# State-space projections as one run of 16 pieces, with the C and B copies ahead of the sigmoids

## The edit

The two rounds become one run of 16 pieces in straight-line code; the waits at the end of a round go with them, and every wait counts pieces from 0 to 15. In ScalarE's list `take_bc` (lag 3) now stands before `gates` (lag 2), and in TensorE's list `project_b` (lag 3) stands before `project` (lag 2). The operations of a piece stay as they were.

```diff
+        LANES = B * GROUPS
...
+            def lanes_of(u):
+                half = u // GROUPS % 2
+                return u // (2 * GROUPS), slice(64 * half, 64 * half + 64), slice(u % GROUPS * GROUP, (u % GROUPS + 1) * GROUP)
...
-                for step in range(min(lags), STEPS + max(lags)):
+                for step in range(min(lags), LANES + max(lags)):
...
                 @block.vector
-                    with dve.Fori(0, 2) as h:
-                        c = Chain(dve, s["dve"], h * CHAIN)
-                        dve.wait_ge(s["round"], h + 1)
+                    c = Chain(dve, s["dve"])
+                    dve.wait_ge(s["round"], 1)
...
                 @block.scalar
-                    with act.Fori(0, 2) as h:
-                        act.wait_ge(s["round"], h + 1)
+                    act.wait_ge(s["round"], 1)
...
-                            if u == STEPS - 1:
-                                at(act, s["bz"], h, STEPS)
-                                at(act, s["gout"], h, 16 * STEPS, 16 * STEPS)
-                                at(act, s["gd"], h, STEPS)
-                                act.sem_inc(s["round"], 1)
-
-                        steps_of([(0, take_x), (2, gates), (3, take_bc)])
+                    steps_of([(0, take_x), (3, take_bc), (2, gates)])
...
                 @block.tensor
-                    with pe.Fori(0, 2) as h:
-                        pe.wait_ge(s["round"], h + 1)
+                    pe.wait_ge(s["round"], 1)
...
-                        steps_of([(0, turn), (2, project), (3, project_b)])
+                    steps_of([(0, turn), (3, project_b), (2, project)])
```

More of the change, by code:

```diff
@@ L1232, in ssm_stage @@
         mz0 z0 zr0 sq0 v0 lg0 r0 n0 mz1 z1 zr1 sq1 v1 lg1 r1 n1 init flagp flag fix dvs
-        y dd go xs gd xd turn_xd state""" + " " + " ".join(f"gl{i}" for i in range(4)))
+        y dd go xs gd xd state""" + " " + " ".join(f"gl{i}" for i in range(4)))
     with ExitStack() as ctx:
@@ L1429, in ssm_stage @@
             gated_bias = psb("gated_bias", [P, 2, 4, D])
-            def at(eng, sem, h, count, per=STEPS):
-                if count > 0:
-                    eng.wait_ge(sem, h * per + count)
+            def lanes_of(u):
+                half = u // GROUPS % 2
+                return u // (2 * GROUPS), slice(64 * half, 64 * half + 64), slice(u % GROUPS * GROUP, (u % GROUPS + 1) * GROUP)
             def steps_of(stages):
                 lags = [lag for lag, _ in stages]
-                for step in range(min(lags), STEPS + max(lags)):
+                for step in range(min(lags), LANES + max(lags)):
                     for lag, emit in stages:
-                        if 0 <= step - lag < STEPS:
+                        if 0 <= step - lag < LANES:
                             emit(step - lag)
@@ L1446, in _ @@
                     pool.memset(xc[:, :, N + 1:N + 2], 0.0).then_inc(s["round"], 1)
[L1447 to L1462, removed]
+                    for u in range(LANES):
+                        first = u // GROUPS * BATCH_TILES + 4 * (u % GROUPS)
+                        at_least(pool, s["xd"], u - 1)
+                        pool.wait_ge(s["gg"], u + 1)
+                        pool.tensor_tensor(gated_bias[:, u % 2, :, :], gate[:, u % 2, :, :], d_row[:, None, :].broadcast_to((P, 4, D)),
+                                           ALU.mult).then_inc(s["gd"], 1)
+                        pool.wait_ge(s["gd"], u + 1)
+                        x_ = sh.x[:, first:first + 4, :]
+                        pool.tensor_tensor(x_, x_, gated_bias[:, u % 2, :, :], ALU.add).then_inc(s["xd"], 1)
                 @block.sync
                 def _(sp):
-                    for u in range(2 * STEPS):
+                    for u in range(LANES):
                         sp.wait_ge(s["gg"], u + 1)
@@ L1470, in _ @@
                         sp.dma_start(gate_scratch[:, 4 * u:4 * u + 4, :], gate[:, u % 2, :, :]).then_inc(s["gout"], 16)
-                    sp.wait_ge(s["gout"], 2 * 16 * STEPS)
+                    sp.wait_ge(s["gout"], 16 * LANES)
                 @block.vector
                 def _(dve):
-                    CHAIN = 4 * STEPS
-                    with dve.Fori(0, 2) as h:
-                        c = Chain(dve, s["dve"], h * CHAIN)
-                        dve.wait_ge(s["round"], h + 1)
[L1480 to L1521, removed]
@@ new lines, in _, with normalise @@
+                    c = Chain(dve, s["dve"])
+                    dve.wait_ge(s["round"], 1)
+                    def normalise(u):
+                        at_least(dve, s["tx"], u - 1)
+                        for j in range(4):
+                            i = u // GROUPS * BATCH_TILES + 4 * (u % GROUPS) + j
+                            ins = dve.tensor_scalar(xn[:, u % 2, j, :], sh.x[:, i, :], sh.rstd[:, i:i + 1],
+                                                    sh.shift[:, i:i + 1], ALU.mult, ALU.add)
+                        ins.then_inc(s["xn"], 1)
@@ new lines, in convolve @@
+                    def convolve(u):
+                        q = u % GROUPS
+                        at_least(dve, s["xc"], u + 1 if q == GROUPS - 1 else u + 2)
+                        at_least(dve, s["cps"], u - 3)
+                        at_least(dve, s["xg"], u - 3)
+                        for tap, first in ((1, True), (0, False), (2, False)):
+                            for k in range(KD):
+                                src = xc[:, k, q * GROUP + tap:(q + 1) * GROUP + tap]
+                                dst = xf[:, u % 4, k, :]
+                                if first:
+                                    ins = dve.tensor_scalar(dst, src, cols[:, k, 1:2], cols[:, k, 3:4], ALU.mult, ALU.add)
+                                else:
+                                    ins = dve.scalar_tensor_tensor(out=dst, in0=src, scalar=cols[:, k, tap:tap + 1],
+                                                                   in1=dst, op0=ALU.mult, op1=ALU.add)
+                                if tap == 2:
+                                    if k == 1:
+                                        ins.then_inc(s["conv"], 1)
+                                else:
+                                    c.link(ins)
@@ new lines, in gate_input, with add_gate_bias @@
+                    def gate_input(u):
+                        at_least(dve, s["sig"], u + 1)
+                        at_least(dve, s["bps"], u - 1)
+                        dve.tensor_tensor(xg[:, u % 2, :, :], xf[:, u % 4, :, :], sig[:], ALU.mult).then_inc(s["xg"], 1)
+                    def add_gate_bias(u):
+                        at_least(dve, s["sg"], u + 1)
+                        at_least(dve, s["gout"], 16 * (u - 1))
+                        at_least(dve, s["gd"], u - 1)
+                        dve.tensor_tensor(gate[:, u % 2, :, :], ps[:, 2:4, :].rearrange("p c (j d) -> p (c j) d", j=2),
+                                          gate_row[:, None, :].broadcast_to((P, 4, D)), ALU.add).then_inc(s["gb"], 1)
@@ L1523, in _ @@
+                    steps_of([(0, normalise), (1, convolve), (2, gate_input), (2, add_gate_bias)])
                 @block.scalar
                 def _(act):
-                    with act.Fori(0, 2) as h:
-                        act.wait_ge(s["round"], h + 1)
[L1528 to L1554, removed]
-                            if u == STEPS - 1:
-                                at(act, s["bz"], h, STEPS)
-                                at(act, s["gout"], h, 16 * STEPS, 16 * STEPS)
-                                at(act, s["gd"], h, STEPS)
-                                act.sem_inc(s["round"], 1)
-                        steps_of([(0, take_x), (2, gates), (3, take_bc)])
@@ new lines, in _, with take_x @@
+                    act.wait_ge(s["round"], 1)
+                    def take_x(u):
+                        q = u % GROUPS
+                        at_least(act, s["tx"], u + 1)
+                        at_least(act, s["conv"], u - 2)
+                        for k in range(KD):
+                            ins = act.activation(xc[:, k, 1 + q * GROUP:1 + (q + 1) * GROUP], ps[:, k, :], ACT.Identity,
+                                                 bias=cols[:, k, 5:6], scale=cols[:, k, 4:5])
+                        ins.then_inc(s["xc"], 1)
@@ new lines, in gates @@
+                    def gates(u):
+                        at_least(act, s["ig"], u + 1)
+                        at_least(act, s["xg"], u)
+                        for k in range(KD):
+                            ins = act.activation(sig[:, k, :], ps[:, 4 + k, :], ACT.Sigmoid, bias=cols[:, k, 6:7])
+                        ins.then_inc(s["sig"], 1)
+                        at_least(act, s["gb"], u + 1)
+                        act.activation(gate[:, u % 2, :, :], gate[:, u % 2, :, :], ACT.Sigmoid).then_inc(s["gg"], 1)
@@ new lines, in take_bc @@
+                    def take_bc(u):
+                        h, q, span = lanes_of(u)
```

(82 more changed lines are left out.)

## What the kernel has to compute

```python
x_norm = _layernorm(x, ln_in_g, ln_in_b)
xc = conv1d(x_norm transposed, conv_w, padding 1, one filter of 3 taps per channel) + conv_b
x_norm = x_norm + xc transposed
gate_all = x_norm @ gate_w.T + gate_b
gate, input_gate = (gate_all[..., :H], gate_all[..., H:])     # H = 256
gate = jax.nn.sigmoid(gate)
Bm = x_norm * jax.nn.sigmoid(input_gate) @ B_w.T + B_b        # 64 states
Cm = x_norm @ C_w.T + C_b
...
_, ys = jax.lax.scan(step, state0, (Bm, Cm))                  # the recurrence
return (ys @ D_w.T + D_b) * gate
```

## Where the time went without the edit

| what | us |
|---|---|
| median of 3 runs | 3391.05 (3389.92 to 3392.19) |
| the profiled execution, its time and its span | 3390.4, 3388.6 |
| span of the projections in the trace (first normalisation to last copy) | 1766.4 to 2056.5 |
| busy in 1766 to 2058: PE, DVE, ACT, POOL | 216.8, 142.8, 87.0, 76.5 |
| granted clock in 1786 to 1893 and in 1893 to 1930 | 0.90, 0.72 |
| one piece, from start to start at full clock, TensorE: transposes; input gate; gate; C; B | 0.93 to 1.04; 3.4; 3.4; 1.7; 1.7 |
| one piece, VectorE: normalise; convolve (two and four operations); gated input; gate bias | 1.37; 1.13 and 2.99; 1.22; 1.22 |
| one piece, ScalarE: take x; input-gate sigmoid; gate sigmoid; C copy; B copy | 1.45; 1.26; 1.06; 0.68; 0.68 |
| one piece, GpSimd: gate times bias row; addition to x | 2.35; 2.35 |

### Profiler output for the unedited kernel

One profiled execution on the slowest core, in us unless ns is written; L12 is line 12 of the kernel. 1 busy time (PEld: TensorE's weight loads), 2 busy tenths in 40 slices (PEclk: granted clock), 3 DMA queues, 4 the chain that ended last, 5 costly groups with the idle time before them and its releaser, 6 DMA issues. The chain is left out here.

```text
span 3388.6 us, 53216 instructions
## 1 busy us (share of the span) xinstructions
PE 2766.8 (82%) x17900; PEld 1863.4 (55%) x17901; DVE 1693.8 (50%) x2840; ACT 1018.5 (30%) x2311; POOL 991.8 (29%) x1049
## 2 busy tenths in 40 slices
PE   4888978978972899999958677766099999999994
PEld 2665665655652566666634335745066666666662
DVE  4565465465467888888745453356322222222222
ACT  2343353453452222222213235632022222222220
POOL 1001001001002455545512232232475180001885
PEclk9899899899896999999968886568599999999997
DMA  3000000000002400000000000025132131111333
GB/s 116 2 2 2 2 2 1 2 2 1 2 2 88 174 1 0 0 0 0 1 15 31 25 37 7 0 71 180 65 128 101 56 104 51 45 45 58 104 111 101
DMA packets 89607, 147.02 MB, mean 43 GB/s; under 512 B 12824, under 2 KB 67736, under 8 KB 89240
## 3 DMA queue, kind: packets, MB, share of 16 engines
q1 hardware_dynamic: 75400, 104.63, 9.2%
q0 software_dynamic: 14016, 39.86, 3.6%
HBM read 71.05 MB, written 73.40 MB: 43 GB/s over the span
## 5 line engine op out<-in xcount | busy, mean ns | idle before, releaser
L2243 PE MATMUL moe_ps<-moe_w,moe_xT 128*128 x1216 | 549.4, 595 | 1.7 <-ACT moe_xT L2271 1.7
L2291 DVE TENSOR_TENSOR moe_y<-moe_sg,moe_ps 128x512 f32<-128x512 f32 x152 | 104.5, 688 | 704.7 <-PE moe_ps L2243 669.4
L2243 PEld LDWEIGHTS moe_ps<-moe_w,moe_xT 128*128 128x128 f32 x1216 | 231.9, 191 | 229.7 <-issue 222.1
L1177 PE MATMUL ffn_ps_gu<-ffn_w_gu_T,ffn_xqT 128*128 128x352 f32 x1024 | 324.3, 470 | 5.0 <-DVE ffn_h L1142 4.5
L2260 PE MATMUL moe_ps<-moe_w,moe_yT 128*128 x1216 | 287.5, 380 | 0.0
L2135 POOL DMA_INDIRECT moe_ya<-rows_out,moe_pos x128 | 124.9, 976 | 469.1 <-issue 341.8
L334 POOL TENSOR_TENSOR x<-x,att_bo 128x256 f32 x64 | 46.2, 757 | 734.0 <-DVE att_xn L353 734.0
L1177 PEld LDWEIGHTS ffn_ps_gu<-ffn_w_gu_T,ffn_xqT 128*128 128x128 f32 x1024 | 191.6, 192 | 122.8 <-issue 26.8
L1198 PE MATMUL ffn_ps_y<-ffn_w_d_T,ffn_hqT 128*128 128x256 f32 (+1 forms) x768 | 195.3, 396 | 51.2 <-ACT ffn_hqT L1066 50.0
L2260 PEld LDWEIGHTS moe_ps<-moe_w,moe_yT 128*128 128x128 f32 x1216 | 219.4, 190 | 23.5
L1085 POOL TENSOR_TENSOR ffn_ah<-ffn_ah,ffn_mh 128x704 f32<-128x704 f32 x64 | 108.5, 1695 | 296.3 <-DVE ffn_ah L895 296.3
(11 more groups left out here) (348 smaller groups left out, 5357.3 us busy)
## 6 DMA issues: line engine op xcount, KB each, us to landing
rows_in<-ffn_zeros SPq DMA_DIRECT2D x38, 512.0 KB, 5.9
moe_xi<-rows_in SPq DMA_DIRECT2D x152, 128.0 KB, 2.1
rows_out<-moe_yo SPq DMA_DIRECT2D x152, 128.0 KB
x<-in_hidden SPq DMA_DIRECT2D x8, 1024.0 KB, 12.0
gate_scratch<-ssm_gate SPq DMA_DIRECT2D x16, 512.0 KB, 2.6
ssm_gin<-gate_scratch SPq DMA_DIRECT2D x16, 512.0 KB, 4.0
moe_w<-in_w1T SPq DMA_DIRECT2D x2, 4096.0 KB, 19.4
out<-x POOLq DMA_DIRECT2D x12, 512.0 KB, 3.6
```

What stands on the lines that cost most here:

```text
L1177: ins = pe.matmul(ps_gu[:, n, 0:FF_HALF], xqT[:, slot, k * P:(k + 1) * P], w_gu_T[:, k, n * FF_HALF:(n + 1) * FF_HALF], start=(k == 0), st ...
L2243: ins = pe.matmul(ps[:, 1 + 2 * slot + half, :], xT4[:, slot, k * P:(k + 1) * P], w1[:, k, bass.ds(expert * (2 * INTER) + half * INTER, IN ...
L2291: dve.tensor_tensor(y[:, slot, :], sg[:, slot, :], ps[:, 2 + 2 * slot, :], ALU.mult).then_inc(s["y"], 1)
```

## A guess before measuring

It took a 12.3 us ring from transposes to normalisation to bound the projections: intervals fall from 253.6 to 181 us (73 less), the end by 6; of 79 us, 3 were kept for clock dips, giving 3315 us, range 3306 to 3333.

## Timing with the edit

New time over old: 0.9772, so faster.

| | before | after |
|---|---|---|
| median, us | 3390.49 (3389.92 to 3392.19, 4 runs) | 3313.29 (3307.88 to 3314.71, 4 runs) |
| ratio | 1 | 0.9772, 95% interval 0.9757 to 0.9788 |
| span of the profiled execution, us | 3388.6 | 3312.7 |
| first input-gate products to the next phase, us | 275.1 | 202.4 |
| TensorE busy in the projections; granted clock | 216.5 of 291.2 us; 0.84 | 194.3 of 217.8 us; 0.95 |

The kernel is 77.2 us faster by the medians, against 76 us forecast. Of the 75.9 us by which the traced span is shorter, 72.6 us lie between the first input-gate products and the next phase.

The account below looks back on a forecast made before the run.

Parts of the forecast that it names:

- the seam: Projections, interval between the two rounds: pipeline drains and refills, some 35 us; the change was to remove it.
- The idle time is paid again in clock: Projections, TensorE: each piece waits 3.27 us for ScalarE's C copy, and the four C products then take 3.68 us.
- The ring: Projections: chain from transposes through convolution, gate bias and normalisation to the next transposes ends last, 12.3 us a turn.
- The table behind the forecast: TensorE in the projections: 1.0 + 1.7 + 3.4 + 3.4 us from transposes to gate products; about 11.4 us work a piece.
- The sum: Projections: thirteen intervals of 12.3 us and two of 10.4 us, 181 us; 79 us saved with the end, 3 kept back.
- The end: Last input-gate products to the phase's end: 21.4 us before, about 15 us left, 6 us less.
- The forecast of a kernel slower by 60 us: TensorE stays at low clock, some 22 us a piece, 60 us over today's phase: 3450 us; chance of slower 0.02.
- The milder miss: Projections: GpSimd holds up VectorE's normalisation too, 2.35 us a piece: 3346 us; no chance of its own given.

## Looking back

### Why the prediction held, and where it was off

The prediction was 3315 us, 76 us less; measured were 3313.29 us, ratio 0.9772 (0.9757 to 0.9788), 77 us less.

In what follows an interval is the time from the start of one piece's input-gate products to the start of the next piece's, the seam is the interval between the two rounds, in which the pipeline drains and refills, and the phase goes from the first input-gate products to the start of the recurrence.

**The main cause.** TensorE no longer waits in every piece for ScalarE's copy of the piece before's C products, which had stood behind both sigmoids, and with that it keeps its full clock. With the two orders changed alone, rounds kept, the kernel took 3330.55 us, 58.4 us less than before: three quarters of the gain. By the two ratios (0.9828 and 0.9772) one run of pieces adds about 19 us to that; in the traces the phase is 15.2 us shorter for it (217.6 and 202.4 us). The two parts overlap: one run with the old orders gained 28.6 us alone, and 58.4 and 28.6 are 10 us more than the 77 us of both. Part of that is the drain at a round's end, which is itself shorter with the new orders: the seam fell from 35.8 to 30.1 us with them.

**"The idle time is paid again in clock": right.** With one run of 16 pieces and the old orders, three needless products per piece set into the wait made the kernel faster, from 3360.37 to 3339.16 us, and the granted clock went from 0.91 to 1.00. The phase takes 247.7 us with the wait, 228.9 us with it filled, and 202.4 us in the kernel after. So on top of the single run the orders bring 45.2 us there: some 19 us are clock, and 26 us the wait itself, less what then limits the interval in its place. The Trainium skill's page "TensorE: Matmul & The Clock Gate", Part 1, has the array at 1.2 GHz after idling and 2.4 GHz when kept busy. The granted clocks agree: 0.50 before and 0.51 after in the first 20 us of the projections, where TensorE has idle times of up to 7.0 us, and 1.00 from there on in the kernel after. The same wait did not cost the same each time: in the kernel with one run and the old orders, behind waits of 2.98 us, the C products took 1.93 us in two pieces and 3.67 us in another, and no run here shows what decides it.

**The seam: right.** The interval between the rounds was put at 35 us and forecast to become an ordinary one; 35.8 us became 12.64 us.

**The ring, forecast at 12.3 us: mis-sized, it is 12.64 us.** The ring is the chain transposes, take x, convolution, gated input, gate bias, normalisation, and then the next transposes. The prediction said that the gate products end near 9.6 us after the transposes' start, when VectorE comes free for the gate bias, so that the B products cost almost nothing. They end at 10.0 us: the transposes start at 1881.58, the B products 1.0 us later, then 1.9 us of B, 3.5 us of input gate and 3.5 us of gate. The table behind the forecast had 1.7 for B and 3.4 for each of the others; 0.1 to 0.2 us at each step. That table was wrong, and the trace before had the right sizes already:

```profile
1787.47 3.62 PE L1589 MATMUL ssm_ps<-ssm_gate_w,ssm_xf 128*128 128x256 f32 x16
1791.02 1.93 PE L1596 MATMUL ssm_ps<-ssm_xf,ssm_c_w 128*64 128x512 f32 x4
...
1840.90 1.88 PE L1605 MATMUL ssm_ps<-ssm_xg,ssm_b_w 128*64 128x512 f32 x4
1842.71 1.09 PE L1573 MATMUL ssm_ps<-ident,ssm_xn 128*128 128x128 f32 x8
...
1875.24 3.70 PE L1582 MATMUL ssm_ps<-ssm_xf,ssm_gate_w 128*128 128x512 f32 x8
1878.78 3.62 PE L1589 MATMUL ssm_ps<-ssm_gate_w,ssm_xf 128*128 128x256 f32 x16
```

From start to start the gate products take 3.55 us, the B products 1.81 us, and input-gate products behind B products 3.54 us. TensorE's work for a piece, put at 11.4 us (the table's own figures add up to 11.2), is 11.9 us in the kernel after: 12.64 us less the 0.75 us idle. VectorE, free at 9.7 us, waits 0.38 us. With half of the B products left out the interval was 12.2 us and VectorE had no idle time there, so its own ring was sized right and the B products are what lies above it.

**The sum.** Thirteen intervals of 12.3 us and two of 10.4 us (the last pieces have no transposes) were 180.7 us; they are 187.7 us. Of the 7.0 us, 4.1 us are the twelve intervals of 12.64 us. Another 2.3 us are the first interval, 14.60 us: the first piece's input-gate products run at the low clock for most of their 5.66 us, and the forecast had given it an ordinary length. The two short intervals are 0.3 us longer each. The end, from the last input-gate products to the recurrence, was put at 15 us and is 14.8 us. Thus the phase gained 72.6 us where 79 us were summed, of which 3 us had been held back. That the total came within 2 us is in part luck: the first input-gate products start 0.8 us sooner in this trace, and everything behind the projections takes 2.5 us less, neither of which the change touches. In the trace with only the two orders changed the first input-gate products start 6.1 us sooner than before, though nothing ahead of them was changed, and the four runs of the kernel after lie 7 us apart.

**What did not come.** The forecast of a kernel slower by 60 us had TensorE at the low clock throughout, with 22 us a piece: after the first 20 us the granted clock is 1.00. (With 22 us for each of the fifteen intervals and 15 us at the end the phase would have been 70 us longer than the 275.1 us before, not 60.) The milder miss, GpSimd holding up VectorE's normalisation in every piece, did not come either: its four operations take 1.37 us, as before. GpSimd does hold up the convolution's first two operations, 2.92 us instead of 1.13 us, as the prediction had taken from one piece of the trace before. The Trainium skill's page "SBUF — State Buffer", section "SBUF: two separate sides", calls the port pair that VectorE and GpSimd share an exclusive lock, which the one that starts first holds for its whole instruction. The trace agrees in the main: GpSimd's operation starts at 1883.90 and ends at 1886.25; the first of VectorE's two starts at 1884.19 and takes 2.34 us, to 0.28 us behind that end, and the second takes 0.55 us.

**Both orders are needed.** All three of these kernels have one run of pieces. With ScalarE's order alone the kernel took 3400.9 us (one execution), slower than the kernel before (3388.94 us), as the B copy then stood before the sigmoids while TensorE made the B products last. With TensorE's order alone it took 3363.46 us, as with neither (3360.37 us).

### What to carry to other kernels

A short wait that comes in every turn of a pipeline can cost the clock on top of its own length: look at how long the same products take just behind it. When the order of one engine's list is changed, trace the ring through the other engines' lists too; in one run of pieces the two reorderings gave nothing singly (3363.46 and 3400.9 us against 3360.37 us) and 47 us together (3313.29 us). To forecast a new interval, add starts to starts from a piece where the same operations follow each other, since 0.1 to 0.2 us a step made the interval 0.34 us too short here, twelve times over.

### What the runs showed of the hardware

C and B products of 64 columns run side by side on TensorE when one goes to partitions 0 to 63 and the other to 64 to 127. The timeline of PE before shows it at one change of batch element, where the C products of the new one meet the B products of the old:

```profile
1999.15 0.64 PE L1596 MATMUL ssm_ps<-ssm_xf,ssm_c_w 128*64 128x512 f32 x1 [3.14 <-ACT ssm_ct L1551]
1999.26 0.61 PE L1605 MATMUL ssm_ps<-ssm_xg,ssm_b_w 128*64 128x512 f32 x1
1999.63 0.59 PE L1596 MATMUL ssm_ps<-ssm_xf,ssm_c_w 128*64 128x512 f32 x1
1999.71 0.59 PE L1605 MATMUL ssm_ps<-ssm_xg,ssm_b_w 128*64 128x512 f32 x1
...
2001.09 1.09 PE L1573 MATMUL ssm_ps<-ident,ssm_xn 128*128 128x128 f32 x8
```

All eight are through by 2001.09, 1.94 us behind the first, where they took 3.57 us one after the other in the filled kernel (1876.72 to 1880.29). The interval was 13.06 us, the shortest of that round but for its first. The Trainium skill's page "TensorEngine Tiling (Array Packing)", section "Key Properties", says that different tiles can execute in parallel; the trace agrees. The kernel after gives this up: its B products follow the transposes or, in the last pieces, the C products of the same piece, which go to the same half.

Filling a wait with needless products made a kernel 21 us faster (3360.37 to 3339.16 us), which no sum of busy times would have shown.

Input-gate products take 3.54 us from their start to the next group's behind the B products of 64 columns, and 3.43 us behind the transposes (1875.24 to 1878.78 and 1938.45 to 1941.88 in the trace before; lengths 3.70 and 3.60 us).
